# All-chunk attention: values projected whole one chunk ahead, keys two chunks ahead beside pair 0, key spread after the scores of pair 3

### What is the reference?

```python
def _L0_xattn_ref(v, k, q, wq, bq, wk, bk, wv, bv, wo, bo):
    qh = _split_heads(q @ wq + bq, B)      # (64, 16, 64, 8)
    kh = _split_heads(k @ wk + bk, B)      # k = v = ctx_1024
    vh = _split_heads(v @ wv + bv, B)
    logits = jnp.einsum('bhqd,bhkd->bhqk', qh, kh) / jnp.sqrt(jnp.float32(DEPTH))
    weights = jax.nn.softmax(logits, axis=-1)
    attn = jnp.einsum('bhqk,bhkd->bhqd', weights, vh)
    return attn.transpose(0, 2, 1, 3).reshape(B, S, D_MODEL) @ wo + bo
...
x = _layernorm(x + _L0_xattn_ref(ctx_1024, ctx_1024, x, ...), axis=-1)
```

### What does the change do?

All 512 columns of a chunk's values are projected into one bank beside pair 1 of the chunk before, with one semaphore, and copied in four ScalarE copies of twice the size in place of eight; only chunk 0 keeps its second half in the old place. From chunk 1 on, the keys of chunk n + 2 are projected, copied and split beside pair 0 of chunk n. SyncE loads the context three chunks ahead as soon as the values of the chunk in that buffer are projected, and issues the 16 spreading transfers of chunk n + 2 once pair 3 of chunk n is scored. The waits that go with the new order are added.

```diff
+    def project_whole_v(self, pe, bank, u):
+        for pair in range(BC // 2):
+            at = pair * P
+            mm = pe.matmul(bank[:, at:at + P], self.C[:, u, at:at + P], self.w_qkvo[:, 2], start=True, stop=True)
+        mm.then_inc(self.v_whole_ready, 1)
...
+    def copy_whole_v(self, act, bank, n, u):
+        act.wait_ge(self.v_whole_ready, n)
+        for b in range(2):
+            for h2 in range(2):
+                v = bank[b * S:(b + 1) * S].rearrange("p (b c k d) -> p b c k d", b=BC // 2, k=2, d=DH)[:, :, :, h2, :]
+                act.copy(self.Vbd[h2 * S:(h2 + 1) * S, u, b:BC:2, :, h2, 0:DH], v).then_inc(self.v_whole_copied, 1)
...
 # SyncE
-            def reload(n, u):
-
-                sp.wait_ge(v_ready[1], n + 1)
-                sp.dma_start(C[:, u], w["ctxT"][:, bass.ds(n * W + 2 * W, W)]).then_inc(c_loaded[u], 16)
-                spread(n + 2, u)
-
+            def reload(n):
+                if n == 2:
+                    sp.wait_ge(v_ready[1], 1)
+                else:
+                    sp.wait_ge(keys.v_whole_ready, n - 2)
+                sp.dma_start(C[:, n % 2], w["ctxT"][:, bass.ds(n * W, W)]).then_inc(c_loaded[n % 2], 16)
+
+            if chunk_count > 2:
+                reload(2)
             for n in range(chunk_count - 2):
-                reload(n, n % 2)
+                if n + 3 < chunk_count:
+                    reload(n + 3)
+                sp.wait_ge(s_ready, (n + 1) * PAIRS)
+                spread(n + 2, n % 2)
...
 # TensorE, weigh and turn
+                if inside(n, -1) and pr == 0:
+                    pe.wait_ge(keys.v_whole_copied, 4 * n)
+                if not inside(n, -1) and pr == 2:
+                    pe.wait_ge(v_copied[1], 4)
...
+                if pr == 0 and inside(n, -1):
+                    pe.wait_ge(ot_copied, n)
...
 # TensorE, beside
+                    if inside(n, -1) and inside(n, 2):
+                        pe.wait_ge(q_copied, keys.QUARTERS + n + 1)
+                        keys.project_k(pe, z1[:], n + 2, u)
+                if pr == V_AT and n == 0:
+                    keys.project_v(pe, z0, 1, u)
+                if pr == 1 and inside(n, 1):
+                    pe.wait_ge(q_copied, keys.QUARTERS + n + 1)
+                    if inside(n, -1) and inside(n, 2):
+                        pe.wait_ge(k_copied, n + 3)
+                    keys.project_whole_v(pe, z1, 1 - u)
...
-                if pr == 2 and inside(n, 2):
-                    pe.wait_ge(v_copied[0], n * 4 + 8)
+                if pr == 2 and n == 0 and inside(n, 2):
+                    pe.wait_ge(keys.v_whole_copied, 4)
                     keys.project_k(pe, z1[:], n + 2, u)
...
 # ScalarE, beside
+                    if inside(n, -1) and inside(n, 2):
+                        act.wait_ge(k_spread[u], (loads(n, u) - (0 if u else 16)) * H)
+                        keys.copy_k(act, z1[:], n + 2, u)
-                if pr == V_AT:
+                if pr == V_AT and n == 0:
                     keys.copy_v(act, z0, 1, n, u)
                 if pr == 1 and inside(n, 1):
-                    keys.copy_v(act, z1, 0, n + 1, 1 - u)
-                if pr == 2 and inside(n, 2):
-                    if n:
-                        act.wait_ge(k_spread[u], (loads(n, u) - (0 if u else 16)) * H)
+                    keys.copy_whole_v(act, z1, n + 1, 1 - u)
+                if pr == 2 and n == 0 and inside(n, 2):
                     keys.copy_k(act, z1[:], n + 2, u)
...
 # VectorE
-                    if pr == 2 and inside(n, 2):
+                    if pr == (0 if inside(n, -1) else 2) and inside(n, 2):
                         keys.low_k(dve, z1[:], n + 2, u)
```

More of the change, by code:

```diff
@@ L615, in __init__ @@
         self.v_ready, self.v_copied = [sem(f"v{u}_ready") for u in range(2)], [sem(f"v{u}_copied") for u in range(2)]
+        self.v_whole_ready, self.v_whole_copied = sem("v_whole_ready"), sem("v_whole_copied")
         self.out_ready, self.out_copied, self.own_ready = sem("out_ready"), sem("out_copied"), sem("own_ready")
@@ L942, in beside @@
                         keys.project_q(pe, g, z1[:], n + 1)
-                if pr == V_AT:
-                    if inside(n, -1) and norm.has(n - 2):
-                        pe.wait_ge(norm.logvar_ready, norm.count(n - 2))
[L946 to L952, removed]
+                    if inside(n, -1) and inside(n, 2):
[8 more added lines that the diff above has]
+                    keys.project_whole_v(pe, z1, 1 - u)
+                if pr == 2 and inside(n, -1):
+                    if norm.has(n - 2):
+                        pe.wait_ge(norm.logvar_ready, norm.count(n - 2))
+                    else:
+                        pe.wait_ge(v_copied[1], 4)
                     project_o(n - 1)
-                if pr == 2 and inside(n, 2):
-                    pe.wait_ge(v_copied[0], n * 4 + 8)
+                if pr == 2 and n == 0 and inside(n, 2):
+                    pe.wait_ge(keys.v_whole_copied, 4)
                     keys.project_k(pe, z1[:], n + 2, u)
                 if pr == 3 and inside(n, 2):
+                    pe.wait_ge(keys.v_whole_copied, 4 * n + 4)
                     pe.wait_ge(k_copied, n + 3)
@@ L965, in beside @@
                         pe.wait_ge(router.placed, 1)
-                        pe.wait_ge(v_copied[0], 4 * chunk_count)
+                        pe.wait_ge(keys.v_whole_copied, 4 * LAST)
                         pe.wait_ge(norm.x_ready, norm.count(LAST - 2))
```

### What does the profiler show before the change?

The page is one execution under the profiler, slowest core; times in us unless marked ns, Lnnn a source line. Parts: engine busy times, 40 slices in busy tenths (PEclk is TensorE's granted clock), DMA queues, the critical chain, the costliest instruction groups (busy, mean ns, idle before and its releaser), DMA issues. The chain is left out here.

```text
span 619.4 us, 11702 instructions; the slowest of 8 cores (608.4 to 619.4 us)
## 1 busy us (share of the span) xinstructions
PE 563.4 (91%) x4732; PEld 394.9 (64%) x4732; DVE 382.9 (62%) x708; ACT 330.2 (53%) x560; POOL 226.2 (37%) x221
## 2 busy tenths in 40 slices
PE   4899999987998899999999889898999997888997
PEld 2677777745776676777566454465578773655774
DVE  1555554578786778775278756899765524514564
ACT  3177776783877767776355438000034615655665
POOL 1436659914422332110044343122542003442653
PEclk9899999999998999999999999899999999989999
DMA  8910000002221222210000005000000000200000
GB/s 206 293 71 2 1 1 1 0 7 38 44 44 38 53 30 43 43 26 1 2 0 2 1 20 187 1 0 1 1 3 2 3 2 5 87 1 0 1 1 17
DMA packets 9732, 19.77 MB, mean 32 GB/s; under 512 B 4112, under 2 KB 5904, under 8 KB 8784
## 3 DMA queue, kind: packets, MB, share of 16 engines
q1 hardware_dynamic: 9680, 19.04, 12.7%
HBM read 15.11 MB, written 0.26 MB: 25 GB/s over the span
## 5 line engine op out<-in xcount | busy, mean ns | idle before, releaser
L1096 DVE TENSOR_REDUCE s_top<-s_s_ps 128x16 f32<-128x1024 f32 x36 | 44.1, 1225 | 34.6 <-PE s_s_ps L887 27.7
L717 POOL CAST s_Qbd<-s_Q 32x512 fp32r<-32x512 f32 x56 | 34.1, 610 | 81.4 <-ACT s_Q L679 78.5
L1026 ACT ACTIVATE s_E<-s_E 128x1024 f32<-128x1024 f32 x36 | 37.9, 1054 | 27.5 <-DVE s_E L1098 27.3
L887 PE MATMUL s_s_ps<-s_Kbd,s_Qbd 64*128 64x256 f32 x432 | 35.6, 295 | 14.2 <-DVE s_E L1098 6.4
L917 PEld LDWEIGHTS s_o_ps<-s_Vbd,s_PT 128*64 128x64 f32 x1152 | 36.7, 138 | 17.2 <-issue 10.6
L1098 DVE TENSOR_TENSOR s_E<-s_s_ps,s_top 128x1024 f32<-128x1024 f32 x36 | 44.1, 1224 | 1.2
L1340 POOL TENSOR_TENSOR s_h<-s_u,s_a 128x512 f32<-128x512 f32 x16 | 20.2, 1283 | 61.5 <-ACT s_u L1309 61.5
L887 PEld LDWEIGHTS s_s_ps<-s_Kbd,s_Qbd 64*128 64x128 f32 x432 | 28.4, 185 | 21.8 <-issue 19.4
L917 PE MATMUL s_o_ps<-s_Vbd,s_PT 128*64 128x18 f32 x1152 | 40.3, 213 | 1.7 <-ACT s_PT L1058 1.7
L1058 ACT COPY s_PT<-s_t_ps 128x512 f32<-128x512 f32 x72 | 38.3, 583 | 6.7 <-PE s_t_ps L903 6.2
L2413 ACT ACTIVATE s_share<-s_E 128x128 f32<-128x128 f32 (+7 forms) x8 | 5.6, 694 | 67.9 <-DVE s_E L2541 67.9
(11 more groups left out here) (486 smaller groups left out, 1465.9 us busy)
## 6 DMA issues: line engine op xcount, KB each, us to landing
s_Kbd<-s_K SPq DMA_DIRECT2D x112, 32.0 KB
s_C<-in_ctxT SPq DMA_DIRECT2D x9, 256.0 KB, 3.3
others<-in_xT SPq DMA_DIRECT2D x1, 1792.0 KB, 13.8
s_raw_experts<-in_s_gate SPq DMA_DIRECT2D x1, 1280.0 KB, 9.7
s_raw_experts<-in_s_up SPq DMA_DIRECT2D x1, 1280.0 KB, 12.3
s_raw_experts<-in_s_down SPq DMA_DIRECT2D x1, 1280.0 KB, 5.7
s_w_down<-in_s_down SPq DMA_DIRECT2D x1, 1024.0 KB, 11.0
s_raw_experts<-in_s_gate SPq DMA_DIRECT2D x1, 1024.0 KB, 13.1
```

Of the source, the lines that this page charges most:

```text
L717: pool.tensor_copy(Qbd[rows, part, :, i % 2], Q[rows, part].bitcast(F32)).then_inc(placed, 1)
L887: mm = pe.matmul(s_ps[:, tile, columns], Qbd[u][rows, q, at], Kbd[rows, u, :, k, at], start=(q == 0), stop=(q == k == 1 and not masked))
L1026: act.activation(E[:, pr % 2], E[:, pr % 2], ACT.Exp, scale=DH ** -0.5).then_inc(exp_ready, 1)
L1096: dve.tensor_reduce(top[:, e], s, AX_X, ALU.max).then_inc(top_ready, 1)
```

### How long did it take before?

| what | before |
|---|---|
| time, median of 3 (lowest to highest) | 620.55 us (619.73 to 621.33) |
| profiled execution: its time, its span on the slowest core | 621.32 us, 619.4 us |
| spans of the cores | 608.4 us (core 6) to 619.4 us (core 4) |
| mean granted TensorE clock, core 6 and core 4 | 0.994 and 0.980 |
| busy share of the span: TensorE, VectorE, ScalarE, GpSimd | 91%, 62%, 53%, 37% |
| TensorE busy in 226.40 to 244.90 us (about one chunk of this stage) | 17.59 of 18.50 us |

### What did the forecast say?

TensorE was taken to bound the attention stage. Removing 5.7 us of waits and adding 2.0 us of stalls gave 3.7 us off, taken as 3.4: 617.2 us, between 613.5 and 621.5.

### Faster or slower?

Change in run time: -1.3%.

| what | before | after |
|---|---|---|
| time, median | 620.61 us (4 runs, 619.73 to 621.33) | 613.06 us (4 runs, 612.22 to 647.02) |
| profiled execution: its time, its span on the slowest core | 621.32 us, 619.4 us | 612.22 us, 610.2 us |
| spans of the cores | 608.4 to 619.4 us | 605.1 to 610.2 us |
| attention stage at full clock (core 6), between the two marks below | 141.60 us | 138.09 us |
| the same on the slowest core | 145.58 us (core 4) | 138.28 us (core 3) |

The ratio is 0.9865, with a 95% interval of 0.9828 to 0.9901. The kernel became faster by 7.5 us, about twice what was forecast. One of the four executions after the change took 647.02 us with one die at a clock of about 0.9; it counts in the median (612.88 us without it) and is left out of the ratio.

A forecast was written before the change was run, and what follows sets the result against it.

The forecast's parts named there:

- The wait and its removal: Before pair 0's scores of a new chunk: TensorE's idle waits for spread keys vanish, about 5.7 us of 6.2 removed.
- other cores might have smaller waits: Allowance across cores: waits may be smaller than on the core read, so 3.4 us off is taken, not 3.7.
- The new stall for the shared bank: Value projection in chunks 1 to 5 waits about 0.5 us for the keys' bank; counted as 4 x 0.5 = 2.0 us.
- The three terms of its sum: From pair 3's turn: ScalarE's root 2.2 us, key copy 0.69, VectorE's low part 0.74; bank free after 3.65 us.
- the first would replace an old wait: In chunk 1 the new stall of about 0.5 us takes the old wait's place, so only four stalls count.
- The sum at full clock: Attention stage: removed waits of 5.7 us less new stalls of 2.0 us give 3.7 us off.
- The step that failed: the clock: TensorE's granted clock: no gain in the sum, named only as the strongest way to slower; chance of slower 0.11.
- one more slow stretch: On TensorE: another low-clock stretch of the kind core 4 has would give about 623 us; chance of slower 0.11.

### Why the prediction had the wait right and its price too low

The kernel became 7.5 us faster (620.6 to 613.1 us) because TensorE no longer pauses before each new chunk. On the slowest core about half of that is the pauses themselves, less the new stalls; the other half is that TensorE no longer falls to half its clock behind the longer ones.

**The wait and its removal: right.** The forecast read the idle time before the first scores of a chunk, those of pair 0 (6.2 us, six times), as the wait for 16 spreading transfers that take 10.65 us to issue, and said that it would go. It went on every core. Two kernels show that this wait was the point: the kernel before with only 12 of the 16 transfers, all else unchanged, took 610.9 us against 620.1, and the changed kernel with its spread started late again took 630.8 us against 620.1. With the values whole and early but the keys projected in their old place, the time was that of before (622.4 us, ratio 1.0035). The forecast took 0.3 us off its sum because other cores might have smaller waits; they had 5.5 to 6.6 us, four of them more than the core that was read.

**The new stall for the shared bank: right.** The forecast had a stall of 0.5 us in chunks 1 to 5, as keys and values use one bank of PSUM a pair apart. The trace has five of 0.50 us. (The three terms of its sum, 2.24, 0.69 and 0.74 us, make 3.67 and not 3.65 us, which changes nothing.) That the first would replace an old wait also held.

**The sum at full clock: right, helped by two missed terms that nearly cancel.** The forecast had 3.7 us off. On core 6, whose clock was full in the attention stage in both traces, the stage took 141.60 us before and 138.09 after: 3.5 us. Waits of 5.5 us went and stalls of 2.5 us came. Two small terms were missed. The query projection had waited about 0.15 us in each of five chunks for the low part of the keys, and no longer does. Before, on core 4, its weight load waits for VectorE's low part (240.74), and scores at 258.16 are followed by the projection 1.05 us later:

```profile
240.74 0.30 PEld L648 LDWEIGHTS s_scores_ps<-others,s_w_qkvo 128*128 128x128 f32 x2 [0.28 <-DVE s_K L722]
...
258.16 0.97 PE L887 MATMUL s_s_ps<-s_Kbd,s_Qbd 64*128 64x256 f32 x12
259.21 1.12 PE L648 MATMUL s_scores_ps<-others,s_w_qkvo 128*128 128x512 f32 x2
```

After, on core 3, the projection follows 0.90 us behind its scores:

```profile
213.64 0.97 PE L907 MATMUL s_s_ps<-s_Kbd,s_Qbd 64*128 64x256 f32 x12
214.54 1.12 PE L649 MATMUL s_scores_ps<-others,s_w_qkvo 128*128 128x512 f32 x2
```

And one wait for ScalarE near the end of the stage grew from 0.2 to 0.7 us. So 5.5 + 0.7 - 2.5 - 0.5 gives 3.2 of the 3.5 us; the other 0.3 us were not traced.

**The step that failed: the clock.** The prediction priced each pause by its duration alone, so the clock behind the pauses stood in its sum at nothing, and it named the clock only as a risk in the other direction ("a TensorE without these pauses might be granted less"). It was the reverse. It also put one more slow stretch at some 6 us (623 against 617), where one of 3.4 us costs 1.7 us. On core 4, the slowest before, pauses of 1.68 and 1.62 us were each followed by about 3.4 us at half clock (1.2 in place of 2.4 GHz), which costs 1.7 us of work each. With them the stage took 145.6 us on that core, against 138.3 on the slowest core after: 7.3 us. In numbers: 6.2 of waits, 3.4 of clock and 0.7 for the query projection, less 3.0 of new waits, make 7.3 us. The two spans differ by 9.2 us (619.4 and 610.2 us); most of what is left over lies ahead of the stage, where nothing was changed: core 4 came to the stage 2.3 us later than core 3 after the change.

That the pause brings the low clock was tested by filling it. With three filler matmuls in each pause of the kernel before, the transfers still took their 10.65 us and more to issue, the half-clock stretches behind the pauses were gone on all cores, and the time fell by 3.6 us (617.4 against 621.0). In the changed kernel with its spread started late, fillers of three, five or nine matmuls in the pauses took the ratio to the kernel before from 1.021 to 0.999 (630.8 and 620.7 us, on two chips). The Trainium skill, "TensorE: Matmul & The Clock Gate", Part 1, says that the clock is set "based on how busy the PE has been recently" and names the same two levels; by that rule the filler should help. The traces agree, with a granted clock of 1.00 in 150 to 280 us on all eight cores of the filled kernel, where five had less without the filler.

What would have shown it ahead of the result: the windows view of the stage for two cores. Core 4 had a granted clock of 0.89 in 190 to 222 us and core 6 had 1.00, in the same program. The forecast compared the mean clocks of whole spans and never asked where the low stretches stood.

The measured 613.06 us lay 0.4 us under the low end of the range (613.5). The range was set around the waits, with its long side towards slower.

**What stays open.** In the kernel before, most pauses were 0.8 to 0.9 us long, some 1.2 to 2.0 us. The issuing of the 16 transfers ahead of one long pause took 11.42 us on core 4 in place of 10.65, and on core 1, without that delay, the pause at this place was 0.80 us. What delayed the issuing was not tried.

### What carries over to other kernels?

When transfers are issued one by one from a queue, the time to issue them all (here 16 in 10.65 us) belongs on the path of whatever reads the result; start them as soon as their buffer is free, and move their producer forward if it is what holds them back. A pause of TensorE in a stage that it bounds can cost more than its length: look at the granted clock behind it, core by core, before pricing it. Where a pause can't be removed, a few filler matmuls in it can give back the clock's part.

### What did the runs show of the hardware?

Over the seven kernels, within the attention stage, 173 pauses of TensorE before the first scores of a chunk were longer than 0.4 us. None of the 109 pauses under 1.0 us was followed by a low clock (one that began in the pause or up to 4 us behind it), nor were 19 of the 20 from 1.0 to 1.5 us. Of the 18 from 1.5 to 1.7 us it was 8, and of the 26 longer ones 21. Two cores with pauses of equal length at the same place could differ: 1.61 us was followed by half clock on core 3 and by full clock on core 7 of the kernel before. Of the 30 low stretches, all at 0.50 of full speed, 19 lasted 3.4 us, six 6.8, four 10.2 and one 13.7 us.

Nor does the length of a pause decide alone. At the entrance of the stage TensorE paused for 2.13 us on all 56 core traces (seven kernels, eight cores), and a low stretch came with it on only 12; on 43 of them a pause of 1.53 to 1.55 us followed, and none of these was followed by a low clock. What sets these apart from the pauses of the loop was not tried.

The stall of the value projection for the bank, until VectorE had read the low part of the keys, was 0.50 or 0.51 us in every chunk from 1 to 5, on all cores of the kernel after.
